# One product for values and head weights in a macaron MoE / sparse-attention block, with later table products in both MoEs

## The diff under test

1. `values(g)` and `iw(g)` become one stage `vw(g)`, at the place where `iw` was. Per group and chunk of 128 tokens it has two matmuls of 288 columns for the high part of x (wv hi | w_iw hi | wv lo | w_iw lo) and two of 144 for the low part (hi columns alone), each chunk in a bank of its own: 6, 7, 1, 2, or 1 to 4 for group 3. ACT makes 4 copies of 144 columns, DVE 4 adds of 144, 2 casts, 2 copies into IW and 2 subtractions. Relus of `l` wait for all of it.
2. V of groups 1 to 3 is made early, so it is parked (in SP, the tile of the exponents, or in `xn`), written to DRAM by `vkeep` (512 KB, SP's queue) and read back by two `vback` (256 KB each, SP's queue) behind pv(16g-2) and pv(16g-1). `pv` waits for `vin0` or `vin1`; the users of the parking tiles wait for `vs`.
3. wv is brought first in `fill3`, in place of the last wqi piece, and halved at (1,1), behind `iws`, three small copies of w_iw into the joint weight tile VW.
4. `ready`: an exponent of one column behind l(1,13), so that the exponent's table is loaded there.
5. q(3) and q(4) are issued before the l of units 1 and 2.
6. First MoE: `tables` and `tail` behind `tm(5)`, `offs` behind gu(7) instead of gu(6). Second MoE: `offs` behind gu(6) instead of down(3).

```diff
--- before.py
+++ after.py
@@ -132,10 +132,10 @@
-    yield from [("tag", 0, 3)] + spread(0, 3, 1) + high(*parts[4:6]) + part_of("gu", 5) + [("tables", 0), ("tail", 0)]
-    yield from part_of("tm", 5) + part_of("down", 4) + high(*parts[6:9]) + low(*parts[1:3]) + part_of("gu", 6) + [("offs", 0, 7)]
+    yield from [("tag", 0, 3)] + spread(0, 3, 1) + high(*parts[4:6]) + part_of("gu", 5) + part_of("tm", 5)
+    yield from [("tables", 0), ("tail", 0)] + part_of("down", 4) + high(*parts[6:9]) + low(*parts[1:3]) + part_of("gu", 6)
...
-    yield from part_of("gu", 7) + low(*parts[5:7]) + part_of("tm", 7) + part_of("down", 6) + high(*parts[12:16])
+    yield from part_of("gu", 7) + low(*parts[5:7]) + [("offs", 0, 7)] + part_of("tm", 7) + part_of("down", 6) + high(*parts[12:16])
@@ -180,22 +180,21 @@
-            yield from bring(("wqi", 7))
+            yield from bring(("sm", 2))
...
-            yield from split("act", "dve", ("wqi", 6)) + bring(("sm", 2), ("wo", 0))
+            yield from split("act", "dve", ("wqi", 6)) + [("iws",)] + split("act", "dve", ("sm", 2))
+            yield from bring(("wqi", 7), ("wo", 0))
...
-        elif (s, late) == (2, 1):
-            yield from split("act", "dve", ("wqi", 7))
...
-            yield from split("act", "dve", ("sm", 2), ("wo", 0)) + [("gain", 0, 3, 0)]
+            yield from split("act", "dve", ("wqi", 7), ("wo", 0)) + [("gain", 0, 3, 0)]
...
-    yield from [("project", 0, 0), ("iw", 0), ("qi", 0, 0)]
+    yield from [("project", 0, 0), ("vw", 0), ("qi", 0, 0)]
@@ -250,21 +249,23 @@
-    yield from [("project", 0, 1), ("iw", 1), ("qi", 1, 0)]
+    yield from [("project", 0, 1), ("vw", 1), ("vkeep", 1), ("qi", 1, 0)]
...
+        if h == 13:
+            yield ("ready",)
...
-    yield from drip(1) + [("project", 0, 2), ("iw", 2), ("qi", 2, 0)] + drip(1)
+    yield from drip(1) + [("project", 0, 2), ("vw", 2), ("vkeep", 2), ("qi", 2, 0)] + drip(1)
...
-    yield from [("values", 0), ("l", 2, 0), ("qi", 2, 1)] + bring(pieces[0])
+    yield from [("l", 2, 0), ("qi", 2, 1)] + bring(pieces[0])
@@ -349,12 +350,12 @@
-            yield from [("pv", U - 2), ("values", g)]
-        if U == 0:
-            yield from ahead_to(2)
+            yield from [("pv", U - 2), ("vback", g, 1)]
+        if U < 3:
+            yield from ahead_to(U + 2)
...
-                yield from [("project", 0, gi), ("iw", gi)]
+                yield from [("project", 0, gi), ("vw", gi), ("vkeep", gi)]
@@ -368,6 +369,8 @@
+            if u == 0:
+                yield ("vback", g, 0)
@@ -402,13 +405,12 @@
-        yield from task_of("gu", k) + task_of("tm", k) + task_of("gl", k - 1) + task_of("gh", k)
+        yield from task_of("gu", k) + [("offs", 1, 6)] * (k == 6)
+        yield from task_of("tm", k) + task_of("gl", k - 1) + task_of("gh", k)
...
-        if k == 5:
-            yield ("offs", 1, 6)
-        elif k == 7:
+        if k == 7:
@@ -482,9 +484,9 @@
-    if kind == "iw":
-        return (1,)
-    if kind in ("values", "flip_p"):
+    if kind == "vw":
+        return (1, 2, 3, 4) if st[1] == 3 else (6, 7, 1, 2)
+    if kind == "flip_p":
@@ -669,6 +672,11 @@
+        VW = RR[:, 23552:24128].rearrange("p (c l n) -> p c l n", c=2, l=2)
+        VD = [dram(f"vd{g}", [128, 1024]) for g in range(1, NG)]
+        PARKED = [SP[:].rearrange("p a b n -> p (a b n)")[:, 0:1024]]
+        PARKED += [xn[:].rearrange("p a b -> p (a b)")[:, 0:1024]] * 2
+        VHOME = [V] + [v.bitcast(f32r).rearrange("p (l t n) -> p l t n", l=2, t=4) for v in PARKED]
@@ -1038,30 +1049,20 @@
-                elif kind == "values":
-                    g = a[0]
-                    t.wait_ge(*lo_of(("sm", 2)))
-                    w = weight(("sm", 2))[2].rearrange("p (l n) -> p l n", l=2)
-                    for c in range(4):
-                        bank = 3 + c // 2
-                        if c % 2 == 0:
-                            free(bank)
-                        o = PS[bank][:, 256 * (c % 2):256 * (c % 2) + 256]
-                        i = 0
-                        for dc in range(2):
-                            wv = w[:, :, 128 * dc:128 * dc + 128]
-                            for s_ in SLOTS[slot(turned(1, g), g)]:
-                                ins = plain(o, s_[:, dc, 128 * c:128 * c + 128], wv, i == 0, i == 3)
-                                i += 1
-                        if c % 2:
-                            ins.then_inc(S["val"], 1)
-                elif kind == "iw":
+                elif kind == "vw":
...
-                    t.wait_ge(S["gates"], 2)
-                    free(1)
-                    narrow(1, "a", g, wiws, NH).then_inc(S["iwp"], 1)
+                    t.wait_ge(*lo_of(("sm", 2)))
+                    t.wait_ge(S["iwset"], 3)
+                    H, L = SLOTS[slot("a", g)]
+                    for c, bank in enumerate(banks(st)):
+                        free(bank)
+                        tok = slice(128 * c, 128 * c + 128)
+                        for dc in range(2):
+                            plain(PS[bank][:, 0:288], H[:, dc, tok], VW[:, dc].rearrange("p l n -> p (l n)"), dc == 0, False)
+                            ins = plain(PS[bank][:, 0:144], L[:, dc, tok], VW[:, dc, 0, :], False, dc == 1)
+                        ins.then_inc(S["val"], 1)
                 elif kind in ("qi", "q"):
@@ -1109,7 +1110,8 @@
-                    t.wait_ge(S["vl"], 2 * g + 2)
+                    t.wait_ge(S["vl"], 2)
+                    t.wait_ge(S[f"vin{b}"], 16 * g)
@@ -1171,6 +1173,9 @@
+                        t.wait_ge(S["vs"], 32 if g == 3 else 0)
+                    elif (key, g) == ("m1", 0):
+                        t.wait_ge(S["vs"], 48)
@@ -1295,14 +1300,22 @@
-                elif kind == "values":
-                    c = n.get("values", 0)
-                    for z in range(2):
-                        t.wait_ge(S["val"], 2 * c + z + 1)
-                        t.wait_ge(S["acc"], 4 * n["l"])
-                        t.wait_ge(S["vl"], 2 * c + z)
-                        src = PS[3 + z][:, :].rearrange("p (t l n) -> p t l n", t=2, l=2)
-                        copy(R[:, 0, 0:256].rearrange("p (t n) -> p t n", t=2), src[:, :, 1, :]).then_inc(S["vr"], 1)
+                elif kind == "ready":
+                    e.activation(SM[:, 0, 0:1], ident[:, 0:1], ACT.Exp)
+                elif kind == "iws":
+                    t.wait_ge(S["sink"], NT)
+                    t.wait_ge(S["gates"], 2)
+                    for l in range(2):
+                        copy(VW[:, 0, l, 128:144], f(wiws[:, 0, NH * l:NH * l + NH])).then_inc(S["iwset"], 1)
+                    copy(VW[:, 1, 0, 128:144], f(wiws[:, 1, 0:NH])).then_inc(S["iwset"], 1)
+                elif kind == "vw":
+                    c = n.get("vw", 0)
+                    t.wait_ge(S["acc"], 4 * n.get("l", 0))
+                    t.wait_ge(S["vl"], 2 * c)
+                    for i, bank in enumerate(banks(st)):
+                        t.wait_ge(S["val"], 4 * c + i + 1)
+                        o = 144 * (i % 2)
+                        copy(R[:, i // 2, o:o + 144], PS[bank][:, 144:288]).then_inc(S["vr"], 1)
                 elif kind in ("qi", "q"):
@@ -1329,8 +1342,8 @@
-                        if b == 0:
-                            t.wait_ge(S["vl"], 2 * n.get("values", 0))
+                        t.wait_ge(S["vl"], 2 * n["vw"])
+                        t.wait_ge(S["iwv"], 2 * n["vw"])
@@ -1464,6 +1477,8 @@
+                    elif name == ("sm", 2):
+                        t.wait_ge(S["iwset"], 3)
@@ -1730,26 +1745,27 @@
-                elif kind == "values":
-                    c = n.get("values", 0)
+                elif kind == "vw":
+                    g = a[0]
+                    c = n.get("vw", 0)
+                    home = VHOME[g]
...
-                        src = PS[3 + z][:, :].rearrange("p (t l n) -> p t l n", t=2, l=2)
-                        rv = R[:, 0, 0:256].rearrange("p (t n) -> p t n", t=2)
-                        t.wait_ge(S["vr"], 2 * c + z + 1)
-                        tt(rv, rv, src[:, :, 0, :], ALU.add).then_inc(S[f"bank{3 + z}"], 1)
-                        t.wait_ge(S[f"bank{3 + z}"], n.get(("bank", 3 + z), 0) + 1)
-                        t.wait_ge(S["ov"], n.get("pv", 0))
-                        e.tensor_copy(VH[:, 2 * z:2 * z + 2, :], rv).then_inc(S["vh"], 1)
+                        rv = R[:, z, 0:288].rearrange("p (t n) -> p t n", t=2)
+                        for k in range(2):
+                            bank = banks(st)[2 * z + k]
+                            t.wait_ge(S["vr"], 4 * c + 2 * z + k + 1)
+                            tt(rv[:, k, :], rv[:, k, :], PS[bank][:, 0:144], ALU.add).then_inc(S[f"bank{bank}"], 1)
+                        for bank in banks(st)[2 * z:2 * z + 2]:
+                            t.wait_ge(*drained(st, bank))
+                        if g >= 2:
+                            t.wait_ge(S["xt"], n["flipped", 1])
```

(36 more changed lines are left out.)

3 lines of the change are left out of this document (2 added, 1 removed).

## What the kernel has to compute

```python
x = x + 0.5 * ffn(layernorm(x))
x = x + attn(layernorm(x))
x = x + 0.5 * ffn(layernorm(x))
```

```python
qi = hadamard((x @ wq_idx).reshape(B, S, 16, 128)); ki = hadamard(x @ wk_idx)
iw = x @ w_iw                                  # 16 head weights of a token
I = einsum('bth,bhts->bts', iw, relu(einsum('bthd,bsd->bhts', qi, ki)))
idx = top 32 of I under the causal mask
v = x @ wv                                     # one head of 128, shared by all 16
o = softmax(q . k[idx] / sqrt(128)) @ v[idx];  out = o @ wo
```

## Where the time went without the edit

| | |
|---|---|
| median of 3 runs | 906.54 us (905.79 to 906.81) |
| profiled execution | 902.41 us, of it span 900.6 us |
| mean granted clock of TensorE | 0.998 of full speed |
| busy: PE, PEld | 870.5 us (97%), 780.8 us |
| busy: DVE, ACT, POOL | 674.6 us (75%), 553.2 us (61%), 392.7 us (44%) |

### One profiled run, no edit

How to read it: one execution, slowest core, us unless ns; L and a number is a source line. 1 busy time by engine, 2 the same in 40 slices (tenths; PEclk the granted TensorE clock), 3 DMA queues, 4 the chain that set the end, 5 groups by cost and what they waited for, 6 DMA issues and landing times.

```text
span 900.6 us, 18942 instructions
## 1 busy us (share of the span) xinstructions
PE 870.5 (97%) x5769; PEld 780.8 (87%) x5769; DVE 674.6 (75%) x2357; ACT 553.2 (61%) x1603; POOL 392.7 (44%) x527
## 2 busy tenths in 40 slices
PE   9979999899999999999999999999999999899997
PEld 5758899788887899998999998999999998689996
DVE  7767678578797887776787776877687776757786
ACT  6745555467565767776566776667567674435562
POOL 0567787210002333333233344445348684226672
PEclk9999999999999999999999999999999999999999
DMA  9245995550000110100000003995001044534474
GB/s 348 106 138 196 342 337 181 128 99 21 1 1 1 36 36 15 35 1 1 1 2 1 1 1 99 319 304 139 1 2 48 24 150 145 245 87 132 131 266 150
DMA packets 52449, 96.23 MB, mean 107 GB/s; under 512 B 5824, under 2 KB 37184, under 8 KB 50304
## 3 DMA queue, kind: packets, MB, share of 16 engines
q1 hardware_dynamic: 44672, 73.20, 25.2%
q0 software_dynamic: 7680, 21.83, 7.7%
HBM read 44.99 MB, written 50.02 MB: 106 GB/s over the span
## 4 chain that ended last, share of the span: by engine, by line
PE 81%; DVE 8%; issue 3%; POOL 3%; ACT 2%; DMA 2%; another core or an unknown queue 1%; DVEq 0%; SPq 0%; POOLq 0%; ACTq 0%
PE ps L843 39%; PE ps L848 33%; PE ps L1105 4%; PE ps L1010 2%; POOL SP L1945 2%; PE ps L981 2%; DVE RR L1373 1%; POOL xg L1899 1%; PE ps L886 1%; DVE PA L1373 1%; DMA RAW<-yr 1%; DMA stage<-wo_in 1%; DVE xl L1373 1%; DVE PA L1779 1%
## 5 line engine op out<-in xcount | busy, mean ns | idle before, releaser
L1945 POOL TENSOR_SCALAR SP<-SP,RC 128x128 f32<-128x128 f32 (+1 forms) x256 | 192.7, 768 | 250.4 <-DVE RC L1828 249.9
L1373 DVE TENSOR_TENSOR RR<-ps,RR 128x256 fp32r<-128x256 f32 (+2 forms) x322 | 157.8, 526 | 70.8 <-ACT RR L1148 69.5
L848 PE MATMUL ps<-RR,RA 128*128 (+1 forms) x894 | 162.6, 319 | 4.0 <-issue 2.1
L1342 ACT ACTIVATE SP<-SP,NB 128x128 f32<-128x128 f32 (+1 forms) x256 | 114.1, 447 | 66.9 <-DVE NB L1818 66.7
L1148 ACT ACTIVATE RR<-ps 128x256 fp32r<-128x256 f32 (+2 forms) x322 | 137.4, 470 | 26.4 <-PE ps L843 23.7
L848 PEld LDWEIGHTS ps<-RR,RA 128*128 128x128 f32 x894 | 129.7, 189 | 9.5 <-issue 7.6
L843 PE MATMUL ps<-xh,RR 128*128 128x512 f32 x368 | 132.5, 404 | 0.0
L1779 DVE SCALAR_TENSOR_TENSOR PA<-R,IW,PA 128x128 f32<-128x128 f32 x240 | 84.9, 417 | 29.8 <-ACT R L1334 29.6
L1913 POOL DMA_INDIRECT yr<-FA,IDX x78 | 84.6, 1084 | 50.1 <-POOL IDX L1907 16.7
L848 PE MATMUL ps<-RR 128*128 128x256 f32 x768 | 103.1, 284 | 0.0
L843 PE MATMUL ps<-xh,RT 128*128 128x512 f32 x272 | 97.2, 402 | 1.4 <-DVE X L1670 1.2
(11 more groups left out here) (250 smaller groups left out, 1885.8 us busy)
## 6 DMA issues: line engine op xcount, KB each, us to landing
xg<-stage SPq DMA_DIRECT2D x15, 1161.0 KB
FA<-xg SPq DMA_DIRECT2D x78, 129.0 KB
kept<-RR SPq DMA_DIRECT2D x8, 1216.0 KB
RR<-kept SPq DMA_DIRECT2D x8, 1216.0 KB, 11.7
...
RAW<-wsh_in SPq DMA_DIRECT2D x6, 384.0 KB, 8.1
```

What stands on the lines that cost most here:

```text
L848: return e.matmul(o, a, c, start=start, stop=stop, skip_group_check=True)
L1342: ins = e.activation(SP[:, k, i, o:o + w], SP[:, k, i, o:o + w], ACT.Exp, scale=-1.0, bias=NB[:, k, 2 * i + z:2 * i + z + 1], accum_out=SM ...
L1373: return e.tensor_tensor(o, p, q, alu)
L1945: ins = e.tensor_scalar(SP[:, k, i, o:o + w], SP[:, k, i, o:o + w], RC[:, k, 2 * i + z:2 * i + z + 1], None, ALU.mult)
```

## A guess before measuring

PE was taken as the bound, busy 97% of the span with 81% of the chain. Terms of -7.56 + 1.1 + 0.4 - 0.3 - 0.9 - 1.25 + 0 - 0.3 - 2.4 gave -11.2: median 906.5 to 895.3 us, range 891.3 to 901.

## Measured

Run time went down by 1.0%.

| | before | changed |
|---|---|---|
| median | 906.22 us (905.79 to 906.81, 4 runs) | 897.03 us (895.68 to 898.08, 4 runs) |
| ratio, 95% interval | | 0.9898 (0.9877 to 0.9920) |
| profiled execution | 902.41 us, span 900.6, clock 0.998 | 898.08 us, span 896.2, clock 0.991 |

The change takes 9.2 us off, 1.0% (7.3 to 11.1 us by the interval). The prediction was 895.3, -11.2, in a range of 891.3 to 901.0: right in direction and range, 2 us too much. The two profiled executions differ by 4.3 us only, since that of before was 3.8 us under its own median and that of the changed kernel 1.05 above.

A forecast was written before the change was run, and what follows sets the result against it.

The forecast's parts named there:

- The products: Attention on PE: four `values` gone, -7.56 us; `vw` in place of `iw` adds 0.28 in each of four groups, +1.1.
- Behind the products: DVE's work between `vw` and `l`: waits of 0.15 in group 1, 0.25 in group 3 (+0.4 us); group 2 -0.3.
- Rivals C and D: C: group 0's load late, groups 1, 3 wait, about 900, 0.08. D: PE's clock falls at four groups, 912, 0.04.
- E: Rival: work taken from PE returns as waits for DVE one unit later; 904.8 us, chance 0.03.
- Start of attention: Wo load issued about 2 us sooner, cutting PE's 1.21 us wait for the deposit into X: -0.9 us.
- q before l: q(3) and q(4) ahead of l in U=1 and 2 cover PE's 0.68 us idle in each: -1.25 us (0 to -1.36).
- The early exponent: Table load of 1.28 us moved from the start of scores to behind l(1,13), PE running on anyway: 0.
- First MoE: PE's 2.60 us wait for the tables goes, but PE would only wait elsewhere: -0.3 us (0 to -1.0).
- theory C: From f1 and f2, first MoE: late offs let PE run ahead, so its wait and clock fall come at turn_x.
- Turn_x itself: Sign in the first MoE: turn_x at about 67.8; 64 or so would show the whole wait and its clock gained.
- Second MoE: Ten matmuls of gu(6) put before `offs` fill PE's wait for the tables: -2.4 us (-1.5 to -2.6).
- Transfers: `vkeep` and `vback` delay nothing, 0; wq piece has 8 us to spare; V for pv(33) has bound +1.8.

The follow-up runs named there:

- e4: Changed kernel with both MoE orders, the q order of units 1 and 2 and the early exponent put back, leaving the joined product: 900.87 us, ratio 0.9937.
- e1: Changed kernel with the first MoE's old order put back (tables before tm(5), offs behind gu(6)): 894.96 us, ratio 0.9874.
- e5: The changed kernel again, unedited, on the chip of another set: 897.06 us, ratio 0.9886.
- e6: e1 with q(3) and q(4) put back behind the l of units 1 and 2: 895.82 us, ratio 0.9880.
- e2: The kernel before with only the first MoE's new order: 907.78 us against 906.37, ratio 1.0008.
- f1: Changed kernel with the first MoE's offs put back behind gu(6), tables still behind tm(5): 900.12 us, ratio 0.9896.
- f2: Changed kernel with the first MoE's tables put back before tm(5), offs still behind gu(7): 896.73 us, ratio 0.9878.
- e8: e1 with the second MoE's two gate products of unit 46 parted into units 46 and 47: 894.74 us, ratio 0.9883.
- e3: The kernel before with only the second MoE's new order (offs behind gu(6)): 902.91 us against 906.37, ratio 0.9970.

## Afterwards

### Why the prediction was right, point by point

- **The products: right.** -7.56 was forecast for `values`; units 17, 33 and 49 are 1.92, 2.08 and 2.08 shorter (1.89 each). `vw` took 1.90 for the forecast 1.98, against 1.70 of `iw`: +0.2 a group instead of +0.28. e4 gives the part's whole.
- **Behind the products: right.** Group 3: unit 14 is 0.61 longer for 0.28 + 0.25. Groups 1, 2 and `values(0)`: -1.37 for -1.89 + 0.56 + 0.15 - 0.3 = -1.48. scores(0) no longer waits its 0.68, but l(2,0) ahead of it now waits 0.71. l(1,0) waits 0.43, a little over the 0.3 that was to show the forecast. Rivals C and D fall, and E too: PE's busy time from the flip to unit 50 is 6.1 less, and the work came back as no wait of that size.
- **Start of attention: somewhat low.** -1.09 for -0.9 + 0.28 = -0.6. The wo load left at 175.00, 5.1 behind the flip (before 171.85, 7.2 behind it), and the deposit was done before `vw`'s last product. The 1.21 before it is gone and 0.24 before l(0,0) is new; the 1.00 at 176.18, for DVE's RA, was 0.65 and 0.22 before.
- **q before l: the mechanism right, the size not.** -1.25 forecast, -0.79 measured, in three traces (the changed kernel, e1, e5), and e6 gives it back. Units 1 and 2 gained 0.60 and 0.90; unit 3 then took 0.72 more. Its l begins 3.25 us behind its scores (307.10 to 310.35) instead of 2.61, and NB is named before it again, with 0.20. The covered wait was counted, its return one unit later not.
- **The early exponent: right**, 0.08.
- **First MoE: the term that failed, by the traces.** "I take -0.3 (0 to -1.0)": the flip comes 2.8 to 3.4 later, outside the bounds on the other side. By time that is not shown (e2: -1.1 to +2.5). The reading was right that DVE is busy nearly throughout (8.21 of 8.80) and that PE would only wait elsewhere; where that is, and what a wait there costs, was put at nothing. It is in front of turn_x. In the four traces with the tables late PE waits 1.70, 2.59 (e5), 2.11 (e2) and 4.64 us (f1) there, in the ten others at most 1.24; in those four alone the clock falls behind it; and the sixteen down products take 4.95, 4.51, 5.84 and 4.90 us, in each of the ten others 3.27. The first turn_g then stands 8.0 to 9.8 us behind turn_x instead of 6.1 (f2: 6.6). So theory C had what costs, and only laid it on the wrong half: the late tables bring it, the late offsets alone do not. In e2 this is the whole loss, since turn_x itself was 0.6 earlier.
- **Turn_x itself: later than forecast.** 70.81 instead of 67.8 is a second loss. In the changed kernel, e5 and f1 DVE stands 1.04, 0.78 and 1.00 us before the add of tm(5); in e8, with the old order and the same shape of the gap, it does the tables in that time. But with the other shape (e2) the silu is done when DVE comes to it, and there is no such hole; the add stands straight behind the work before it, with no wait named (DVE of e2):

```profile
53.69 0.68 DVE L1373 TENSOR_TENSOR FA<-FA,ps 128x512 f32<-128x512 f32 x1
```

So that the tables had filled a hole of DVE is a reading of three traces, and no run tests it. What f2 loses after 80 and f1 before turn_x (DVE idle 2.06, 2.63 and 2.61) stays open.
- **Second MoE: right.** -2.4 forecast, -2.66 to turn_x(1,0), e3 -2.7 by its ratio (in e3's own trace -1.8, with a clock of 0.77 and 0.81 from 772 to 780).
- **Transfers: right.** The second half of V of group 2 was asked for at 563.94, and pv(33) began at 574.57 without a wait (below). The wq piece held back by `vkeep(2)` left SP at 282.01, 5 us later than forecast, and was first used at 293.37 (SP's, PE's and ACT's timelines of the changed kernel). The 8 us to spare had become 5.9 (293.37 - 282.01 - 5.5), and no wait names it.

```profile
282.01 0.43 SPq L1993 DMA_DIRECT2D stage<-wq_in  x1
...
563.94 0.53 SPq L2013 DMA_DIRECT2D V<-vd  x1
```

```profile
574.57 1.22 PE L854 MATMUL ps<-RR,V 128*128 128x512 f32 x6
```

```profile
293.37 0.62 ACT L1150 ACTIVATE RR<-stage 128x512 fp32r<-128x512 f32 x1
```

The sum by the traces: -9.7 from the first flip to the end, in which +1.5 is the fall of the clock at 641, so -11.2 without it; and +3 in the first MoE: -8.2, to be compared with the measured -9.2 (the interval allows -7.3 to -11.1). The measured value lies between this and the -11.2 with no loss in the first MoE, which fits a typical loss there smaller than that of the traces.
